# A two-layer transformer kernel: the last attention and the feed-forward taken one token tile at a time, with all gate and up products first

## What was changed

Seven things move.

1. The eight attention items on the other half's keys become one token tile and two heads each, tile 0 ahead of tile 1. Scores there have 128 moving columns, twice as many products.
2. So that one exponential can cover an item, the other half's keys are divided by their norms before they are transposed (new step `k_unit` on VectorE), not in the exponential's scale.
3. Output product, layer norms, routing and combine weights go by tile (streams `t0`, `t1`). Filler products in that place go from 16 to 4.
4. The sigmoid of the routing becomes an exponential on ScalarE and 1/(1+e) on VectorE.
5. Gate and up products are taken per tile, two planes to a step: 9 steps for each tile, 18 in all, with 128 moving columns. Twelve steps are gated by GpSimd (8 planes before), six by VectorE.
6. All down products are by tile, straight to rows; the transposed accumulation of 13 planes goes away.
7. The list puts all 18 gate and up steps of both tiles ahead of the first down product but one or two, and the weighing behind them.

```diff
-ITEMS = [("ctx", 0, 0)] + [("own", h, kp) for kp in range(KT // 2) for h in range(H1)]
+ITEMS = ([("ctx", 0, 0)] + [("own", 0, h) for h in range(H1)]
+         + [("other", t, pair) for t in range(NT) for pair in range(PAIRS)])
-EARLY = 8
-BY_WEIGHT = 13
-SPINS = [12, 4, 3, 4, 3, 6, 5, 2, 16]
+STEPS = (PLANES + 1) // 2
+WEIGHED = EP // 2
+BY_POOL = [True] * 12 + [False] * 6
+SPINS = [12, 4, 3, 4, 3, 6, 5, 2, 4]
...
-    other.k_rows other.k_high/0 other.k_low/0 other.k_high/1 late.attn/4 late.attn/5 other.k_norm other.k_low/1
-    other.v_rows late.attn/6 set.split/9 other.k_turn/0 other.k_turn/1 late.attn/7 late.attn/8 late.attn/9
...
-    late.wo_first late.attn/18 late.wo set.spin/8 late.no_norm late.z_norm late.z_turn
-    late.route late.pick/0 late.gate_up/0 late.pick/1 late.gate_up/1 late.gate_up/2 late.gate_up/3 late.pick/2
...
+    other.k_rows other.k_norm late.attn/4 other.v_rows late.attn/5 other.k_unit/0 other.k_high/0 other.k_low/0
+    late.attn/6 other.k_unit/1 other.k_high/1 other.k_low/1 set.split/9 other.k_turn/0 late.attn/7 other.k_turn/1
...
+    late.attn/14 late.attn/15 t0.wo/0 late.attn/16
+    t0.wo/1 late.attn/17 t0.no_norm late.attn/18 t1.wo/0 t1.turn t0.z_norm set.spin/8 t0.z_turn t1.wo/1
+    t0.route t0.pick/0 t0.gate_up/0 t0.gated/0 t1.no_norm t0.gate_up/1 t0.gated/1 t0.pick/1 t1.z_norm
+    t0.gate_up/2 t0.gated/2 t0.gate_up/3 t0.gated/3 t0.gate_up/4 t0.gated/4 t1.z_turn t0.pick/2 t0.gate_up/5 t0.gated/5 t0.pick/3
+    t0.gate_up/6 t0.gated/6 t0.gate_up/7 t0.gated/7 t0.gate_up/8 t0.gated/8 t1.route t0.comb_turn t1.pick/0
+    t1.gate_up/0 t1.gated/0 t1.gate_up/1 t1.gated/1 t1.gate_up/2 t1.gated/2 t1.pick/1 t1.gate_up/3 t1.gated/3
+    t1.pick/2 t1.gate_up/4 t1.gated/4 t1.pick/3 t1.gate_up/5 t0.weigh/0 t1.gated/5 t1.comb_turn t0.weigh/1 t1.gate_up/6 t1.gated/6
+    t1.gate_up/7 t0.down/0 t0.weigh/2 t1.gated/7 t0.down/1 t1.gate_up/8 t0.weigh/3 t1.gated/8 t0.down/2 t0.weigh/4 t0.down/3
+    t0.weigh/5 t0.down/4 t0.weigh/6 t0.down/5 t0.weigh/7 t0.down/6 t1.weigh/0 t0.down/8 t0.down/7 t1.weigh/1
+    t1.down/0 t1.weigh/2 t1.down/1 t0.back t1.weigh/3 t1.down/2 t1.weigh/4 t1.down/3 t1.weigh/5 t1.down/4 t1.weigh/6 t1.down/5
+    t1.weigh/7 t1.down/6 t1.down/8 t1.down/7 t1.back
...
+                    z = [xh[:, LATE, tile(t)], xl[:, LATE, tile(t)]]
+                    if i >= 2:
+                        pe.wait_ge(silu_ready, i - 1)
+                    for c, p in enumerate(planes(m)):
+                        last = mm3(GATE_PS[i % 2][:, tile(c)], [plane16(0, p, s) for s in range(2)], z)
+                    last.then_inc(g_psum, 1)
+                    if i >= 2:
+                        pe.wait_ge(*up_free(i - 2))
+                    for c, p in enumerate(planes(m)):
+                        last = mm3(UP_PS[i % 2][:, tile(c)], [plane16(1, p, s) for s in range(2)], z)
+                    last.then_inc(u_psum, 1)
...
-                    nc.scalar.activation(scor[:, :, :], bank(1, SB_)[:, 0:NT * E1].rearrange(
-                        "p (t e) -> p t e", e=E1), ACT.Sigmoid).then_inc(sig_ready, 1)
+                    nc.scalar.activation(scor[:, t, :], Z_PS[t][:, 0:E1], ACT.Exp, scale=-1.0).then_inc(sig_ready, 1)
...
+                elif name == "k_unit":
+                    dve.wait_ge(k_scaled[h], k + 1)
+                    dve.wait_ge(rnk_ready[h], k + 1)
+                    v.tensor_tensor(heads(kf[:, k, :]), heads(kf[:, k, :]),
+                                    rnk[:, h, k, :].unsqueeze(2).broadcast_to([P, H1, D1]), ALU.mult).then_inc(k_unit, 1)
```

More of the change, by code:

```diff
@@ L82 @@
 SPLIT = SLAB_E[:1] + SLAB_K
-ITEMS = [("ctx", 0, 0)] + [("own", h, kp) for kp in range(KT // 2) for h in range(H1)]
+ITEMS = ([("ctx", 0, 0)] + [("own", 0, h) for h in range(H1)]
+         + [("other", t, pair) for t in range(NT) for pair in range(PAIRS)])
 FIRST_ITEMS = 1 + H1
 LAG = 2
-OF_GROUP = [[n for n, i in enumerate(ITEMS) if i[0] == "own" and i[1] // HG == g] for g in range(GROUPS)]
-GROUP_START, GROUP_END = [z[0] for z in OF_GROUP], [z[-1] for z in OF_GROUP]
+GROUP_START = [1, 1 + HG]
+ENDS = [(t, g) for t in range(NT) for g in range(GROUPS)]
+END_ITEM = [FIRST_ITEMS + t * PAIRS + (g + 1) * PAIRS // GROUPS - 1 for t, g in ENDS]
 DV = D1 + 1
@@ L649, in values @@
[L649 to L654, removed]
-                last.then_inc(pv_done, 1)
[L657 to L675, removed]
+                probs = pr[:, n % SLOTS, :]
@@ new lines, in values @@
+                if kind == "own":
+                    g = h // HG
+                    if n == GROUP_START[g]:
+                        if g == 1:
+                            pe.wait_ge(split_ready[OTHER], 2)
+                        for t in range(NT):
+                            mm(PV[g][t][:, 0:HG * DV], pc[:, g * SH + t * P:g * SH + (t + 1) * P],
+                               vc[:, g * HG:(g + 1) * HG, :].rearrange("p h d -> p (h d)"), start=True, stop=False)
+                    for t in range(NT):
+                        for j in range(2):
+                            last = mm(PV[g][t][:, h % HG * DV:(h % HG + 1) * DV], both(probs, j)[:, tile(t)],
+                                      vt[:, j, h, :], start=False, stop=False)
+                else:
+                    for i in range(2):
+                        hd = 2 * h + i
+                        for j in range(2):
+                            last = mm(PV[hd // HG][t][:, hd % HG * DV:(hd % HG + 1) * DV], probs[:, tile(2 * i + j)],
+                                      vt[:, NT + j, hd, :], start=False, stop=(n in END_ITEM and i == j == 1))
@@ L677, in late, with turn_end @@
+                last.then_inc(pv_done, 1)
+            def turn_end(e):
+                t, g = ENDS[e]
+                if e > 0:
+                    pe.wait_ge(aT_ready, e)
+                pe.wait_ge(arow_ready, e + 1)
+                for q in range(PAIRS // GROUPS):
+                    at = (g * PAIRS // GROUPS + q) * P
+                    last = nc.tensor.transpose(both(OUT_TURN, e)[:, tile(q)], arow[:, t, at:at + P], ident)
+                last.then_inc(aT_psum, 1)
             def late(step):
@@ L704, in late @@
                                                   start=(i + s == 0), stop=(i + s == HG))
-                            else:
-                                at = tile(2 * kp + j)
-                                mm(dst, kA[:, h, at], qT[:, h, :], start=True, stop=False)
-                                last = mm(dst, kA[:, h, at], qB[:, h, :], start=False, stop=True)
-                        last.then_inc(sim_psum, 1)
[L710 to L714, removed]
-                elif name == "wo":
-                    turn_group(1)
-                    output_product(1)
+                            elif kind == "own":
+                                mm(dst, kA[:, h, tile(j)], qT[:, h, :], start=True, stop=False)
+                                last = mm(dst, kA[:, h, tile(j)], qB[:, h, :], start=False, stop=True)
+                            else:
+                                hd = 2 * h + j
+                                for i in range(2):
+                                    keys = kA[:, hd, tile(NT + i)]
+                                    mm(dst[:, tile(i)], keys, qT[:, hd, tile(t)], start=True, stop=False)
+                                    last = mm(dst[:, tile(i)], keys, qB[:, hd, tile(t)], start=False, stop=True)
@@ new lines, in late, with tile_step @@
+                        last.then_inc(sim_psum, 1)
+                    if k - LAG - 1 in END_ITEM:
+                        turn_end(END_ITEM.index(k - LAG - 1))
+            def tile_step(t, step):
+                name, m = step if isinstance(step, tuple) else (step, 0)
+                i = t * STEPS + m
+                if name == "turn" and t == NT - 1:
+                    turn_end(len(ENDS) - 1)
+                elif name == "wo":
+                    if t == m == 0:
+                        pe.wait_ge(slab_in[IN_D], 16)
+                    pe.wait_ge(aT_ready, t * GROUPS + m + 1)
+                    n = PAIRS // GROUPS
+                    for q in range(m * n, (m + 1) * n):
+                        last = mm(WO_PS[t][:, 0:P], aT[:, q, tile(t)], W("Wo", q), start=(q == 0), stop=(q == PAIRS - 1))
+                    if m == GROUPS - 1:
+                        last.then_inc(wo_psum, 1)
@@ L718, in late @@
                 elif name == "z_turn":
-                    for t in range(NT):
-                        pe.wait_ge(nrm_ready[LATE], t + 1)
-                        last = nc.tensor.transpose(bank(1, TR)[:, tile(t)], nrm[:, LATE, tile(t)], ident)
-                    last.then_inc(nrmT_psum[LATE], 1)
+                    pe.wait_ge(z_rows, t + 1)
+                    nc.tensor.transpose(Z_PS[t][:, 0:P], nrm[:, LATE, tile(t)], ident).then_inc(zT_psum, 1)
                 elif name == "route":
-                    pe.wait_ge(feat_ready[LATE], 1)
@@ L725, in late @@
[L725 to L735 removed]
+                    pe.wait_ge(z_feat, 2 * t + 2)
```

(146 more changed lines are left out.)

258 lines of the change are left out of this document (102 added, 156 removed).

## The computation

```python
# attention of layer 1 (8 heads of 64), cut
q = l2norm(latents @ Wq) * q_scale
k = l2norm(kv_input @ Wk) * k_scale          # keys: 32 context rows and 512 states
attn = softmax(where(full_mask, q @ k.T * 8.0, max_neg))
x = x + layer_norm((attn @ v) @ Wo, ln_o_w, ln_o_b)
# feed-forward of layer 1, cut
xf = layernorm(x)
scores = sigmoid(xf @ gate_weight.T)
combine = top6_of_the_best_4_of_8_groups(scores + bias)   # weights normalised, times 2.5
for e in range(32):                          # I = 64 hidden units each
    routed += combine[:, e] * ((silu(xf @ gate_e.T) * (xf @ up_e.T)) @ down_e.T)
shared = (silu(xf @ shared_gate.T) * (xf @ shared_up.T)) @ shared_down.T
x = x + routed + shared
```

## Baseline

| | value |
|---|---|
| time, median of 3 runs | 147.13 us (146.97 to 148.31) |
| time of the profiled execution | 146.48 us |
| span in the profile, slowest core | 144.4 us |
| spans of the eight cores | 142.4 to 144.4 us |
| TensorE (PE) busy | 120.9 us, 84% of the span |
| VectorE (DVE) busy | 89.0 us, 62% |
| ScalarE (ACT) busy | 71.4 us, 49% |
| GpSimd (POOL) busy | 64.3 us, 45% |

### Profiler output for the unedited kernel

The page is one execution under the profiler, slowest core; times in us unless marked ns, Lnnn a source line. Parts: engine busy times, 40 slices in busy tenths (PEclk is TensorE's granted clock), DMA queues, the critical chain, the costliest instruction groups (busy, mean ns, idle before and its releaser), DMA issues.

```text
span 144.4 us, 2424 instructions; the slowest of 8 cores (142.4 to 144.4 us)
## 1 busy us (share of the span) xinstructions
PE 120.9 (84%) x846; PEld 90.0 (62%) x846; DVE 89.0 (62%) x290; ACT 71.4 (49%) x147; POOL 64.3 (45%) x89
## 2 busy tenths in 40 slices
PE   6968699668885977959569899999998868899993
PEld 2434445556653956845456688989996355688663
DVE  1579959774689598976998329021304659566651
ACT  3021223645441244756696779977775058833210
POOL 8624505689949326563729204885110306800000
PEclk9999879999999999999999999999999999999999
DMA  5899799700000000000000000000000000000001
GB/s 141 189 334 325 245 338 267 276 0 0 2 0 1 5 0 0 2 2 5 0 0 0 0 0 5 0 0 0 5 0 0 0 0 5 0 2 2 0 0 36
DMA packets 2236, 7.89 MB, mean 55 GB/s; under 512 B 560, under 2 KB 1248, under 8 KB 1840
## 3 DMA queue, kind: packets, MB, share of 16 engines
q1 hardware_dynamic: 1888, 7.64, 16.9%
q10 hardware_dynamic: 336, 0.10, 0.3%
HBM read 7.61 MB, written 0.13 MB: 54 GB/s over the span
## 4 chain that ended last, share of the span: by engine, by line
PE 43%; DVE 30%; ACT 7%; issue 7%; POOL 5%; DMA 5%; SPq 1%; DVEq 0%; POOLq 0%
PE PS L653 9%; DMA s_RW<-rows 5%; PE PS L522 4%; DVE s_X L1292 4%; PE PS L757 4%; DVE s_stat L1183 3%; DVE s_nrm L1198 3%; PE PS L455 3%; PE PS L457 3%; PE PS L456 2%; PE PS L707 2%; PE PS L708 2%; POOL s_rstd L1008 2%; DVE s_mv L1190 2%; PE PS L673 1%
## 5 line engine op out<-in xcount | busy, mean ns | idle before, releaser
L1008 POOL TENSOR_TENSOR s_rstd<-s_ve,s_mhalf 128x2 f32<-128x2 f32 x14 | 10.0, 712 | 21.2 <-DVE s_ve L1193 20.9
L907 ACT ACTIVATE s_pr<-PS,s_shift,s_rnk 128x256 f32<-128x256 f32 x32 | 16.2, 562 | 4.0 <-PE PS L708 3.9
L468 PE MATMUL PS<-s_idle_src 128*128 128x512 f16 x55 | 15.9, 435 | 1.2 <-DVE s_idle_src L1073 1.2
L653 PEld LDWEIGHTS PS<-s_vt,s_pr 128*128 128x128 f32 x128 | 15.8, 191 | 1.0 <-issue 0.2
L653 PE MATMUL PS<-s_vt,s_pr 128*128 128x65 f32 x128 | 16.4, 271 | 0.0
L1023 POOL TENSOR_TENSOR s_nnk<-s_ssk,s_mhalf 128x8 f32<-128x8 f32 x4 | 6.9, 1724 | 11.8 <-DVE s_ssk L1320 11.7
L843 ACT ACTIVATE s_er<-PS,s_slab 128x256 f32<-128x256 f32 x16 | 7.4, 470 | 7.9 <-PE PS L457 7.9
L468 PEld LDWEIGHTS PS<-s_idle_src 128*128 128x128 f16 x55 | 5.7, 108 | 8.1 <-issue 3.4
L930 ACT ACTIVATE s_er<-PS 128x256 f32<-128x256 f32 x17 | 6.5, 384 | 7.6 <-PE PS L457 6.6
L1002 POOL TENSOR_TENSOR s_gbuf<-s_gbuf 128x512 f16<-128x512 f32 (+1 forms) x9 | 9.9, 1105 | 0.7
L455 PE MATMUL PS<-s_xh,s_gbuf 128*128 128x256 f16 x34 | 9.3, 274 | 0.6 <-ACT s_er L930 0.4
(11 more groups left out here) (251 smaller groups left out, 315.2 us busy)
## 6 DMA issues: line engine op xcount, KB each, us to landing
s_gbuf<-slab SPq DMA_DIRECT2D x1, 2176.0 KB, 18.7
s_slab<-slab SPq DMA_DIRECT2D x1, 1360.0 KB, 21.6
s_slab<-slab SPq DMA_DIRECT2D x1, 1024.0 KB, 13.1
s_slab<-slab SPq DMA_DIRECT2D x1, 768.0 KB, 8.8
s_RW<-rows SPq DMA_DIRECT2D x1, 532.0 KB, 7.4
s_slab<-slab SPq DMA_DIRECT2D x1, 516.0 KB, 10.3
s_slab<-slab SPq DMA_DIRECT2D x1, 404.0 KB, 4.4
s_X<-x SPq DMA_DIRECT2D x2, 128.0 KB, 3.8
```

Source lines behind the costliest of these rows:

```text
L468: mm(to, idle_src[:, 0:P], idle_src[:, :], start=True, stop=True)
L653: last = mm(PV[g][t][:, h % HG * DV:(h % HG + 1) * DV], both(pr[:, n % SLOTS, :], j)[:, tile(t)], vt[:, 2 * kp + j, h, :], start=False, st ...
L907: last = nc.scalar.activation(both(pr[:, k % SLOTS, :], j), both(SIM[SIM_BANK[k]], j), ACT.Exp, bias=shift[:, :], scale=rnk[:, hf, t, hd:h ...
L1008: g.tensor_tensor(rstd[:, s, :], ve[:, s, :], mhalf[:, 0:NT], ALU.pow).then_inc(rstd_ready[s], 1)
```

## Timing with the edit

Run time went up by 2.3%.

The changed kernel took 150.64 us (median of 4 runs, 150.25 to 153.26) against 147.19 us: 1.0227 times the kernel before, 95% interval 1.0151 to 1.0302. Timed once more, beside the first three experiments, it took 150.44 us against 147.65 us, a ratio of 1.0215 (1.014 to 1.029). It is slower by about 3.4 us. The medians are of all executions, while the ratios leave out those in which cores were slowed most by a lower granted clock.

A forecast was written before the change was run, and what follows sets the result against it. TensorE was taken to bound the last attention and the feed-forward, waiting between them for norms and routing. The terms, -3.5 + 1.8 + 1.0 = -0.7 us, gave 146.4 us, range 143.8 to 149.2 us.

The forecast's parts named there:

- Gate and up begin 3.5 us earlier, the attention's loss already taken off: Between attention and feed-forward: tile 0 enters norms and routing during tile 1's attention, so gate and up begin about 3.5 us earlier.
- the halved score products: In the attention: score products of half the columns cost about 0.5 us, already taken off the 3.5 us gain.
- The key path's price, 1 us: In the attention: the other half's keys wait for their norms, whose power takes 1.65 us on GpSimd; about 1 us lost.
- 128-column products add 1.8 us of work to the feed-forward: In the feed-forward: gate and up go from 11.1 to 12.6 us, weighing adds 0.2 us; about +1.8 us.
- The unit price of 0.062 us: In the feed-forward: sixteen 128-column products take 0.99 us, 0.062 us each, more than half of a 256-column product's 0.11 us.
- The down products, called even: In the feed-forward: down products by tile cost no more than before; four of 128 columns take 0.95 us.
- Two table loads, 1 us on the path: Tile 1's routing exponential between SiLUs may need two more ScalarE table loads of 1.28 us, 1 us counted on the path.
- the sum for the feed-forward, +2.8 us: In the feed-forward: 1.8 us for the products and weighing plus 1.0 us for table loads.
- the strongest way to the other side: In the feed-forward: VectorE, finishing tile 1's picking before gating and weighing, holds TensorE about 3 us more, giving 149.4 us.

The follow-up runs named there:

- the first three experiments: The changed kernel without table reloads (149.57 us), with tile 0's down products among tile 1's gate and up steps (149.31 us), and with both edits (148.52 us).

## Afterwards

### Why the prediction was wrong

The forecast was 146.4 us (143.8 to 149.2), a little faster than the kernel before. The kernel took 150.6 us against 147.2 us.

The main cause: **TensorE's waits, more than its work.** The change lets the norms and the routing of tile 0 run beside the attention, and that shortens the stretch from the last value product to the first gate product from 9.84 to 4.66 us. But the feed-forward then takes 30.8 in place of 24.2 us, 4.1 us of the increase being idle time of TensorE (5.4 against 1.3 us), and the attention ends 2.1 us later, 1.8 us of that because the other half's keys now wait for their norms. With the keys on their old path, not divided by their norms at all, with no reload of ScalarE's tables, and with tile 0's down products among tile 1's gate and up products, the kernel took 147.0 us, 0.991 times the kernel before. Of the three, the key path is the largest single one (148.5 us with it alone put back and the division left out, 1.77 us of the attention); the reloads are worth 1.1 us and the order 1.05 us of the feed-forward.

Point by point:

- *Gate and up begin 3.5 us earlier, the attention's loss already taken off.* Nearly right: from a common start they begin 3.1 us earlier (5.18 - 2.06). The two parts of that loss were off and made up for each other in part: the key path was put at 1 us and cost 1.77 us; the halved score products were put at 0.5 us and, with the keys on their old path, the attention was 0.29 us longer than before, all other changes to it included.
- *The key path's price, 1 us, comes from the wait for the norms and the power on GpSimd.* The wait is right, its size was not. The chain through the power (1.65 us) ends with the new multiplication 12.5 us after the first score product (88.29 + 0.73 - 76.56), and only then can ScalarE round the keys; on the old path it did so 8.4 us after that product. A second limit lies just behind the first: with the multiplication left out, ScalarE's rounding still stood behind an exponential in its order of work and began 12.2 us after that product, so that the attention gained only 0.3 us. With both limits lifted it gained 1.77 us, and the kernel took 148.5 us. The old order with the division kept was not run; by these rows the norms alone would hold the keys back almost as long.
- *128-column products add 1.8 us of work to the feed-forward.* Too high. The unit price of 0.062 us was read from a row of weight loads (PEld). The products of the changed kernel start 0.056 us apart (twelve from 113.79 to 114.40 us), and gate and up come to 11.3 us for 204 products (204 x 0.0555) against 11.1 us before: almost nothing. TensorE's busy time still grew by 2.5 us. Tile 1's transpose and routing, which moved into this stretch and which the sum had left out, are 0.7 us of that. The down products, called even, are by their starts about 0.6 us more (an estimate: 17 pairs of 128 columns at 0.50 us, 8.5 us, against 13 of 256 columns at 0.43 us and ten of 128 at 0.23 us, 7.9 us). The rest, about 1 us, stays open; short pauses that the records cover are in it.
- *Two table loads, 1 us on the path.* Right: without them the feed-forward took 1.1 us less. The Trainium skill, in "ScalarE: Activation LUTs", section "Rules for kernel authors", asks to group functions by table set and to do all of one set before the next; the trace agrees, with two loads of 1.28 us for one exponential of 0.20 us.
- *The step that failed* is the sum for the feed-forward, +2.8 us, which had work and the loads in it and no waits; it measured +6.5 us. Waits were named, as the strongest way to the other side: about 3 us for tile 1's picking on VectorE, and 149.4 us. That had the kind right and most of the places wrong: of the 5.1 us of waits only 1.1 us were for tile 1's combine weights, the product of its picking; 1.2 us were for tile 0's, 1.0 us for tile 1's rows and 1.8 us for SiLU, where the sum's 1 us for the loads lies. The weights and rows are waited for by transposes that the list puts in front of gate and up products. TensorE stood 1.21 us before tile 0's, until 123.19 us, while the 24 products of tile 1's first gate and up step, which stand behind it, had their rows from 120.79 us on and their places in the accumulator from 122.01 us (gate) and 122.29 us (up) on.
- *Why such waits cost so much here:* in the kernel before, down products stand between the gate and up steps, and TensorE idles 1.3 us in 24.2. In the changed kernel all down products and nearly all weighing stand behind the waits, in the last 12.9 us. Putting tile 0's among tile 1's gate and up steps, with the transpose of tile 1's weights two steps later, gained 1.05 us, so this is shown for a part of the loss only. Some of the gaps can't be filled so: tile 0's down products need its combine weights, and those came at 124.17 us, eleven microseconds after the first gate product.

What stays open: the remaining 4.2 us by which the feed-forward is longer with all three edits. 2.1 us of it are busy time (24.99 us against 22.90 in the feed-forward) and the rest are waits, most of them in tile 0's part (1.2 us for its combine weights, 1.0 us for tile 1's rows). Reordering that part alone gained 0.67 us of the feed-forward, with the table loads still behind it; without the loads it was not tried.

### What to carry to other kernels

When a stage is split so that its parts overlap, list for each engine what stands in its queue while the side chains of the second part run; a product that waits at the head of the queue stops the ready ones behind it (here for 1.2 us, at tile 0's combine weights). Keep work that depends on nothing recent (here the first part's down products) to stand between the steps that wait, and do not group all of one kind ahead of the other. A scale that moves from the end of a computation (the exponential) to its front (the keys) puts its whole chain in front of the consumer, and its cost is read from where the consumer's input can now start, not from the one operation that was added.

### What the runs showed of the hardware

Some small operations of VectorE were stretched while GpSimd was at work. The same multiplication on 32 columns took 0.73 us while GpSimd gated three steps, and 0.24 us when GpSimd was idle; the timeline of the changed kernel has both, and GpSimd's row beside them:

```profile
121.53 0.73 DVE L1437 TENSOR_SCALAR s_comb<-s_comb,s_csum 128x32 f32<-128x32 f32 x1
...
129.61 0.24 DVE L1437 TENSOR_SCALAR s_comb<-s_comb,s_csum 128x32 f32<-128x32 f32 x1
```

```profile
120.81 2.29 POOL L1073 TENSOR_TENSOR s_slab<-s_er,s_fu_copy 128x256 f32<-128x256 f32 x3 [0.17 <-ACT s_fu_copy L799]
```

The stretched one ends at 122.26 us, beside the end of the second of GpSimd's three (120.81 + 2 x 0.76 = 122.33 us). The second such operation, at 122.51 us, ends at 123.14 us, beside the end of the third (120.81 + 2.29 = 123.10 us). Not every operation is stretched: a reduction at 120.92 us took 0.18 us beside the first of the three, and 0.18 us at 129.00 us without. The Trainium skill, in "SBUF — State Buffer", section "Who interferes with whom", says that VectorE and GpSimd share a pair of ports, and that of two instructions that both need the pair the one that issues second is blocked for the whole of the other; the rows agree. The two operations (0.73 and 0.63 in place of 0.24 and 0.19 us) made tile 0's combine weights 0.9 us later, on a chain for which TensorE waited 1.2 us.

A switch of ScalarE's table showed 1.28 us and no more: the load that begins at 122.78 us is followed by the exponential at 124.07 us, and the one before it ended at 122.76 us. The Trainium skill, in "ScalarE: Activation LUTs", section "What ACT_TABLE_LOAD costs", adds a drain of about 1.38 us to each; no row of this case shows one.
